# A graph convolution's row gather: SyncE fetches one tile of 96 row by row instead of one of 48

## The chip, the cores and the metric

The kernel runs on one core of a Trainium2 chip. The metric is the device time of one execution in microseconds, as a median of several executions. One further execution is recorded by the hardware profiler; its times are read from the trace, and recording can itself lengthen an execution.

## What is computed

The reference normalises 6250 rows of 256 numbers, runs a graph convolution of two layers over 100,000 edges, and then a feed-forward block. Cut to what matters:

```python
f = _layernorm(x)                                    # (6250, 256)
h = segment_sum(w[:, None] * (f @ W1)[src], dst) + b1
g = _leaky(concatenate([h, f[root]]))
g = _leaky(segment_sum(w[:, None] * (g @ W2)[src], dst) + b2)
x = x + _leaky(concatenate([g, h[root]]) @ Wl + bl)
# feed-forward: the 3124 rows with the highest router score get
y = gelu(_layernorm(x) @ w1 + fb1) @ w2 + fb2        # hidden width 1024
out = x + chosen * score * y
```

The edges come sorted by `dst`. `dst` is drawn as 6250 u^2, so low rows have many edges and high rows few. `src` is random, so each edge fetches a row of 1 KB from anywhere.

## The kernel before

**Tiles and loops.** The edges are cut into 784 tiles of 128 (two at the end are spare), 4 tiles make a group, 4 groups (q = 0 to 3) an iteration, and 49 iterations (NIT) a layer. They run from the last edge to the first. For each tile the 128 rows named by `src` are gathered from DRAM (`normed_rows` in the first layer, `conv_rows` in the second) into one slot of `ring`, one row for each partition. VectorE builds a selection matrix `S` (128 x 128) for each tile from `dst` and the weight, and TensorE multiplies `S` with the gathered rows and adds the four tiles of a group up in `ps_agg` (L716). VectorE adds the sum to the window of 128 target rows in `acc` (L1161). A group that crosses into a lower window is multiplied again with `S_more`.

**The layers.** Once a window is complete its next steps are placed behind the groups of an iteration: in the first layer transposes and the two products of the convolution, whose result is stored to `conv_rows`; in the second layer the last product, the layer norm and the feed-forward block (`ps_up` L865, `ps_dn` L854). The second layer's gathers start when all but a last part of `conv_rows` is stored.

**Who fetches the rows.** GpSimd issues one indirect DMA for each tile (L434). `ring` holds 8 groups, and before a group GpSimd waits for `group_used`, which VectorE counts up at L1188, so that it can be up to 8 groups ahead. One tile of every 48 is fetched by SyncE instead: in the iterations 3, 6, ... 48 (every `FAR_EVERY`-th, `by_sp`) the last tile of group `FAR_Q` = 1. That is `FARS` = 16 tiles a layer. SyncE's queue takes them in `far_tile`: it waits for `group_used`, so that the slot of the tile before the last is free (there are two slots of its own behind `ring`), loads 32 byte offsets of the table `far` into registers (L343), issues 32 DMAs of one row each (L348), and repeats this four times. After the first 32 rows it waits in `far_done` until the tile before has landed, and tells TensorE (`far_ready`, L355). TensorE waits for `far_ready` ahead of group 1 of every iteration, for the number of SyncE tiles up to there (`(it * 171) >> 9`, which is it / 3).

**Where the tile lies.** `wtab` holds a number for each group, from which TensorE takes the place of the group's last tile: a slot of `ring`, which alternates between two halves with the iteration, or one of the two SyncE slots. VectorE sets this table at the start and turns the halves around for the second layer (L1334 to L1336).

**Queues.** SyncE's queue has before the first layer the loads of x and the stores of `normed_rows`; between the layers the second load of x (L333) and a wait for the last part of `conv_rows`; after the second layer the stores of the result (L373).

Of the kernel before, what the change touches and what calls it, by code (L numbers as in the profile page):

```python
# [17 lines left out]
def gnn_ffn_kernel(nc, x, src, dst, edge_weight, W1, b1, W2, b2, Wl, bl, root_idx,  # L18
                   wr, br, fw1, fb1, fw2, fb2, out):
    f32, i32, i16, f32r, i8 = mybir.dt.float32, mybir.dt.int32, mybir.dt.int16, mybir.dt.float32r, mybir.dt.int8  # L20
    ALU, ACT, AX = mybir.AluOpType, mybir.ActivationFunctionType, mybir.AxisListType
# [10 lines left out]
    NW = -(-N // P)  # L32
# [4 lines left out]
    QG = 4  # L37
# [3 lines left out]
    NIT = -(-E // (RING * P))  # L41
# [4 lines left out]
    CR = NT // CH  # L46
    SPARE = NT - -(-E // P)
    RAWG = 8
    FAR_EVERY, FAR_Q = 3, 1
    FARS = (NIT - 1) // FAR_EVERY  # L50
    FAR_SLOTS = 2
    FAR_PASS = 32
    SBITS = 13
# [12 lines left out]
    CBITS = 6  # L66
# [7 lines left out]
    LOWEST = -3.0e38  # L74

    assert NT == CH * CR and NG == 2 * GR and CR == GR <= P and SPARE < TG and 96 < GR and E > 97 * CH * P
    assert NIT == FARS * FAR_EVERY + 1 and FARS % 2 == 0 and (NW + 1) << CBITS < 1 << SBITS and RAWG < FAR_EVERY * QG
    assert NIT == NW and NACC <= 1 << CBITS

    f_dram = nc.dram_tensor("normed_rows", (NPAD, D), f32).ap()  # L80
# [3 lines left out]
    with ctx:  # L84
        ctx.enter_context(nc.allow_non_contiguous_dma("small bias columns"))

        def sb(name, shape, dt=f32):
            return ctx.enter_context(nc.sbuf_tensor(name, shape, dt))
# [4 lines left out]
        def sem(name):  # L93
            return ctx.enter_context(nc.semaphore(name))
# [54 lines left out]
        lag = sb("lag", [1, 1], i32)  # L149
# [120 lines left out]
        far_loaded, far_table = sem("far_loaded"), sem("far_table")  # L270
        far_landed = [[sem(f"far_landed{l}_{b}") for b in range(FAR_SLOTS)] for l in L2]
        far_ready = [sem(f"far_ready{l}") for l in L2]
# [5 lines left out]
        def within(value, most, least=0):  # L278
            return nc.s_assert_within(value, least, most, skip_runtime_bounds_check_because="the tables it comes from hold clamped values")
# [24 lines left out]
        def _(sp):  # L304
# [32 lines left out]
            def far_tile(l, rows_of, n, b, before):  # L337

                k = within(sp.snap(n * -1 + (FARS - 1)), FARS - 1)
                if before is not None:  # L340
                    sp.wait_ge(group_used[l], n * (FAR_EVERY * QG) + 1)
                for c in range(P // FAR_PASS):
                    _, offsets = nc.values_load_multi_w_load_instructions(  # L343
                        bass.at_runtime_partition(far[0:1, c * FAR_PASS:(c + 1) * FAR_PASS], k), engines=(mybir.EngineType.SP,),
                        min_val=0, max_val=(N - 1) * D * 4, skip_runtime_bounds_check_because="the table holds clamped values")
                    for i in range(FAR_PASS):
                        p = c * FAR_PASS + i
                        sp.dma_start(ring[p:p + 1, SLOTS * TG + b, :].bitcast(i8), rows_of[ds(offsets[i], D * 4)].unsqueeze(0)).then_inc(far_landed[l][b], 16)  # L348
                    if c == 0 and before is not None:
                        far_done(l, 1 - b, before)  # L350
# [329 lines left out]
        def _(pe):  # L680
# [26 lines left out]
            extras, first, step = pe.alloc_register("pe_extras"), pe.alloc_register("pe_lag"), pe.alloc_register("pe_step")  # L707

            def sums(l, i, q, select, tile, last_tile=None):

                pe.wait_ge(acc_step[l], i + 1)
                to = flat(ps_agg[:, ds(i & 1, 1), 0:D])
                for t in range(TG):
                    at = within(pe.snap(tile + t), SLOTS * TG - 1) if last_tile is None or t < TG - 1 else last_tile
                    moving = flat(ring[:, ds(at, 1), :])
                    last = nc.tensor.matmul(to, select[:, t, :], moving, start=(t == 0), stop=(t == TG - 1))  # L716
                last.then_inc(mm_done[l], 1)

            def edge_group(l, it, q):

                v = within(pe.value_load(wtab[0:1, ds(it * -QG + ((NIT - 1) * QG + q), 1)]), (SLOTS * TG + FAR_SLOTS) << SBITS)
                e0 = within(pe.snap(extras), NG * NW)
                e1 = within(pe.snap(e0 + ((v >> CBITS) & ((1 << (SBITS - CBITS)) - 1))), NG * NW)
                last_tile = within(pe.snap(v >> SBITS), SLOTS * TG + FAR_SLOTS - 1) if q == FAR_Q else None
                tile = within(pe.snap(((it + l) & 1) * RING + q * TG), SLOTS * TG - TG)
                short = 16 * SPARE if q == QG - 1 else 0
                if l == 1:
                    pe.wait_ge(landed[1][q], (it >> 1) * LAND + (16 + (1 + NIT // 2) * LAND - short))
                    pe.wait_ge(landed[0][q], ((it + 1) >> 1) * LAND + ((NIT + 1) // 2 * LAND - short))
                    pe.wait_ge(patched[q], 1)  # L730
                else:
                    pe.wait_ge(landed[0][q], (it >> 1) * LAND + (LAND - short))
                    pe.wait_ge(landed[1][q], ((it + 1) >> 1) * LAND + 16)
                    pe.wait_ge(raw_first[q], 1)
                    pe.wait_ge(raw_second, ((it + 63) >> 6) + 1)
                if q == FAR_Q:
                    pe.wait_ge(far_ready[l], ((it * 171) >> 9) + 1)
                pe.wait_ge(s_ready[l], it * QG + (q + 1))
                sums(l, within(pe.snap(e0 + it * QG + q), NG * (NW + 1)), q, S[:, q, :, :], tile, last_tile)
                with pe.If(e0 < e1):  # L740
                    with pe.Fori(e0, e1) as e:
                        pe.wait_ge(more_ready[l], e + 1)
                        sums(l, within(pe.snap(e + it * QG + (q + 1)), NG * (NW + 1)), q, S_more, tile, last_tile)
                pe.reg_mov(extras, e1)

            def rounds(l, steps, stop, ahead_of_steps=None):

                pe.reg_mov(extras, 0)
                pe.reg_mov(step, 0)
                d = within(pe.snap(first), NIT, 1)  # L750
                with pe.Fori(0, d) as it:
                    for q in range(QG):
                        edge_group(l, it, q)
                if ahead_of_steps is not None:
                    ahead_of_steps()
                with pe.If(d < NIT):
                    with pe.Fori(d, NIT) as it:
                        s = within(pe.snap(step), NIT)
                        for q in range(QG):
                            edge_group(l, it, q)  # L760
                            steps[q](s)
                        pe.reg_mov(step, s + 1)
                done = within(pe.snap(step), NIT - 1)
                with pe.If(done < stop):
                    with pe.Fori(done, stop) as s:
                        for q in range(QG):
                            steps[q](s)
# [11 lines left out]
            pe.wait_ge(tables_ready, 1)  # L779
            pe.wait_ge(edges_kept, 3)  # L780
            pe.sem_inc(raw_second, 1)
            pe.reg_mov(first, within(pe.value_load(lag[0:1, 0:1]), NIT, 1))

            def turn_sums(l, s):

# [224 lines left out]
        def _(dve):  # L1010
            V = nc.vector
# [113 lines left out]
            last_tiles = wtab[0:1, :].rearrange("o (w q) -> o q w", q=QG)[:, FAR_Q, :]  # L1125
# [20 lines left out]
            first, step = dve.alloc_register("dve_lag"), dve.alloc_register("dve_step")  # L1146
# [24 lines left out]
            def first_selects(l):  # L1171

                for q in range(AHEAD):
                    select(s_ready[l], S[:, q, :, :], None, (NIT - 1) * RING + PADT + q * TG)
# [122 lines left out]
                    last = V.tensor_scalar(hot, near_src.bitcast(i32), zeros[:, 0:1], of, ALU.max, ALU.is_equal)  # L1297
                last.then_inc(near_ready, 1)

            dve.reg_mov(first, within(dve.value_load(lag[0:1, 0:1]), NIT, 1))  # L1300

            r = within(dve.value_load(rooti[0:1, 2:3]), N - 1)
            root_window, root_node = dve.alloc_register("root_window"), dve.alloc_register("root_node")
# [27 lines left out]
            other_half = float(RING << SBITS)  # L1331
            lk = Links(dve, far_chain, 4)
            for w in range(2):
                lk(V.tensor_scalar(last_tiles[:, w:NIT:2], last_tiles[:, w:NIT:2], other_half * (1 - 2 * w), None, ALU.add))  # L1334
            lk(V.tensor_scalar(last_tiles[:, 0:NIT - 1:2 * FAR_EVERY], last_tiles[:, 0:NIT - 1:2 * FAR_EVERY], -other_half, None, ALU.add))
            V.tensor_scalar(last_tiles[:, FAR_EVERY:NIT - 1:2 * FAR_EVERY], last_tiles[:, FAR_EVERY:NIT - 1:2 * FAR_EVERY], other_half, None, ALU.add).then_inc(far_table, 1)  # L1336
            first_selects(1)
            for q in range(QG):
                tiles = range(q * TG, min(q * TG + TG, FIRST_TILES))
# [76 lines left out]
            lk = Links(dve, sel_chain)  # L1416
# [85 lines left out]
```

## Time and profile before

| | us |
|---|---|
| median of 3 runs | 2071.56 (2065.41 to 2072.13) |
| span of the profiled execution | 2915.3 |
| TensorE busy in it | 1865.9 |
| GpSimd busy in it | 1474.9 |
| VectorE busy in it | 1169.0 |
| SyncE's rows, first and second layer | 1342.0 and 1360.0 |

The profiled execution is 1.41 times as long as the median run, so its rows can't be added up to the measured time without asking which of them the recording has lengthened. Register, branch, semaphore and DMA-issuing instructions don't count as busy; a DMA issued by GpSimd does. A row of the timeline gives the start, the duration, the engine (SPq is SyncE's queue), the line, the operation, and in brackets for how long the engine was idle before and what ended it; "issue" is a stretch in which it waited for nothing that the trace shows.

### The profile page before, as it was taken

Reading aid. Unit: us, or ns where it says so; the run is one execution under the profiler, and the core shown is the slowest. Engines: PE = TensorE matmul, PEld = TensorE weight load, DVE = VectorE, ACT = ScalarE, POOL = GpSimd, SP = SyncE. Lnnn points to the kernel's source line nnn. Section 1 sums busy time; section 2 is a strip of 40 time slices with the busy share of each in tenths; the row PEclk is TensorE's granted clock in tenths of the full one; section 3 lists DMA queues with packets and bytes.
Section 4 is the critical chain, followed back from the end, with each engine's and each line's share of the span. In section 5 each row is a group of like instructions: output and inputs, shape, how many; then the busy total and the mean of one; then the engine's idle time right before and its main releaser. Section 6 shows DMA issues by size and latency. Waiting matters only on the chain.

```text
span 2915.3 us, 49425 instructions
## 1 busy us (share of the span) xinstructions
PE 1865.9 (64%) x7011; PEld 1437.8 (49%) x7012; DVE 1169.0 (40%) x4136; ACT 369.1 (13%) x927; POOL 1474.9 (51%) x1571
## 2 busy tenths in 40 slices
PE   0465646655555556354637888886777686757687
PEld 0344535434443444333526666665666465645475
DVE  6543333332332332222324455444544434434356
ACT  4200000000000000000101111111111111111111
POOL 5455555554555554455344555555555554545430
PEclk9788778777776776767878889988988888978797
DMA  6422222222222322222432222222222222222212
GB/s 202 131 83 81 80 80 80 84 78 74 82 81 78 88 79 75 70 79 77 152 98 72 72 72 81 78 79 75 78 81 76 81 71 69 83 62 82 67 50 88
DMA packets 120873, 244.27 MB, mean 84 GB/s; under 512 B 32822, under 2 KB 71046, under 8 KB 120748
## 3 DMA queue, kind: packets, MB, share of 16 engines
q0 software_dynamic: 73664, 200.90, 24.0%
q1 hardware_dynamic: 35612, 32.02, 3.5%
q10 hardware_dynamic: 11472, 10.27, 1.1%
q14 instruction: 117, 0.96, 0.1%
q8 instruction: 8, 0.13, 0.0%
HBM read 223.42 MB, written 19.64 MB: 83 GB/s over the span
## 4 chain that ended last, share of the span: by engine, by line
SPq 53%; issue 35%; PE 5%; DVE 3%; DVEq 1%; another core or an unknown queue 1%; DMA 1%; ACT 1%; ACTq 0%
SPq L348 45%; SPq L343 7%; PE ps_agg L716 2%; PE ps_dn L854 1%; PE ps_up L865 1%; DVE fw2s L1062 1%; DVE S L1153 0%; ACT xs L480 0%; DVE ring L1442 0%; DMA normed_rows<-xs 0%; DVEq L1193 0%; PE ps_o L804 0%; DVE acc L1161 0%; PE ps_dn L852 0%
## 5 line engine op out<-in xcount | busy, mean ns | idle before, releaser
L716 PE MATMUL ps_agg<-ring,S 128*128 x3136 | 912.1, 440 | 677.0 <-SPq L355 320.3
L716 PEld LDWEIGHTS ps_agg<-ring,S 128*128 128x128 f32 x3136 | 669.1, 221 | 860.1 <-issue 757.8
L434 POOL DMA_INDIRECT ring<-conv_rows,idx x752 | 714.5, 950 | 632.4 <-DVEq L1188 424.2
L434 POOL DMA_INDIRECT ring<-normed_rows,idx x736 | 701.1, 953 | 631.7 <-DVEq L1188 426.7
L1153 DVE TENSOR_SCALAR S<-iota,dstc,wc 128x128 f32<-128x128 int16 x1584 | 454.9, 353 | 377.1 <-issue 360.3
L1161 DVE TENSOR_TENSOR acc<-acc,ps_agg x490 | 206.3, 421 | 893.4 <-PE ps_agg L716 478.4
L716 PE MATMUL ps_agg<-ring,S_more 128*128 x768 | 265.7, 506 | 254.6 <-DVE S_more L1153 150.0
L716 PEld LDWEIGHTS ps_agg<-ring,S_more 128*128 128x128 f32 x768 | 187.6, 254 | 321.3 <-issue 287.9
L854 PE MATMUL ps_dn<-fw2s,hT 128*128 128x256 f32 x848 | 232.7, 434 | 0.0
L854 PEld LDWEIGHTS ps_dn<-fw2s,hT 128*128 128x128 f32 x848 | 179.4, 218 | 49.5 <-issue 21.7
L865 PE MATMUL ps_up<-xnT,fw1s 128*128 128x256 f32 x800 | 195.0, 400 | 8.9 <-issue 7.1
L865 PEld LDWEIGHTS ps_up<-xnT,fw1s 128*128 128x128 f32 x800 | 160.7, 204 | 34.5 <-issue 8.1
L1153 DVE TENSOR_SCALAR S_more<-iota,dmore,wc 128x128 f32<-128x128 int16 x384 | 112.7, 365 | 41.2 <-issue 29.2
L522 ACT ACTIVATE stage<-acc 128x256 f32 (+1 forms) x98 | 40.8, 416 | 541.5 <-DVEq L1192 384.0
L532 ACT ACTIVATE xnT<-ps_t 128x256 f32<-128x256 f32 x49 | 18.8, 383 | 611.9 <-PE ps_t L789 480.2
L568 ACT ACTIVATE hT<-ps_up,fb1c 128x256 f32<-128x256 f32 (+1 forms) x212 | 81.9, 472 | 92.2 <-PE ps_up L865 48.6
L548 ACT ACTIVATE yT<-ps_h,b1c 128x128 f32<-128x128 f32 x98 | 30.6, 363 | 326.9 <-remote 245.6
L1143 DVE SCALAR_TENSOR_TENSOR zT<-yT 128x256 f32<-128x256 f32 x99 | 42.1, 425 | 73.9 <-issue 67.9
L789 PE MATMUL ps_t<-ident,stage 128*128 128x128 f32 x196 | 44.9, 317 | 32.4 <-issue 17.2
L804 PE MATMUL ps_o<-W2s,zT 128*128 128x256 f32 x196 | 64.5, 458 | 0.0
L604 ACT ACTIVATE xn<-rows,norm 128x256 f32<-128x256 f32 x48 | 28.8, 600 | 281.7 <-DVE norm L1377 151.0
L813 PEld LDWEIGHTS ps_h<-xnT,W1s 128*128 128x128 f32 x392 | 55.7, 205 | 4.1 <-ACT xnT L532 0.7
(248 smaller groups left out, 1077.2 us busy)
## 6 DMA issues: line engine op xcount, KB each, us to landing
ring<-normed_rows SPq DMA_DIRECT2D x2048, 1.0 KB
ring<-conv_rows SPq DMA_DIRECT2D x2048, 1.0 KB
ring<-conv_rows,idx POOLq DMA_INDIRECT x752
ring<-normed_rows,idx POOLq DMA_INDIRECT x736
conv_rows<-rows ACTq DMA_DIRECT2D x49, 128.0 KB
xs<-in_x SPq DMA_DIRECT2D x6, 640.0 KB
out_rows<-xs SPq DMA_DIRECT2D x3, 1024.0 KB
xs<-in_x SPq DMA_DIRECT2D x2, 1280.0 KB
```

The lines of the kernel that those rows point to most:

```text
L343: _, offsets = nc.values_load_multi_w_load_instructions(bass.at_runtime_partition(far[0:1, c * FAR_PASS:(c + 1) * FAR_PASS], k), engines=( ...
L348: sp.dma_start(ring[p:p + 1, SLOTS * TG + b, :].bitcast(i8), rows_of[ds(offsets[i], D * 4)].unsqueeze(0)).then_inc(far_landed[l][b], 16)
L434: pool.indirect_dma_start(out=ring[:, slot * TG + t, :], out_offset=None, in_=rows_of, in_offset=bass.IndirectOffsetOnAxis(ap=at, axis=0)) ...
L568: last = nc.scalar.activation(hT[:, b * HB + c, 0:tokens], ps_up[:, c, 0:tokens], ACT.Gelu_apprx_tanh, bias=fb1c[:, b * HB + c:b * HB + c ...
L716: last = nc.tensor.matmul(to, select[:, t, :], moving, start=(t == 0), stop=(t == TG - 1))
L789: last = nc.tensor.transpose(ps_t[:, k * P:(k + 1) * P], stage[:, k * P:(k + 1) * P], ident[:, :])
L804: last = nc.tensor.matmul(ps_o[:, 0:D], zT[:, k, :], W2s[:, k, :], start=False, stop=(k == KC - 1))
L813: last = nc.tensor.matmul(ps_h[:, c * P:(c + 1) * P], W1s[:, k, c * P:(c + 1) * P], aggT[:, k, :], start=(k == 0), stop=(k == KC - 1))
L854: last = nc.tensor.matmul(ps_dn[:, 0:D], hT[:, c, window * P:(window + 1) * P], fw2s[:, c, :], start=False, stop=(c == HC - 1))
L865: last = nc.tensor.matmul(ps_up[:, c, 0:tokens], fw1s[:, k, (b * HB + c) * P:(b * HB + c + 1) * P], of[:, k, :], start=(k == 0), stop=(k = ...
L1153: last = V.tensor_scalar(to[:, t, :], iota[:, 0:P], at, wc[:, ds(column, 1)], ALU.is_equal, ALU.mult)
L1161: V.tensor_tensor(to, to, flat(ps_agg[:, ds((i + 1) & 1, 1), 0:D]), op=ALU.add).then_inc(acc_step[l], 1)
```

## The change

`FAR_EVERY` goes from 3 to 6. SyncE has a tile in iterations 6, 12, ... 48 alone, 8 a layer, and GpSimd gathers those of 3, 9, ... 45 as it does all others. All SyncE tiles now lie in even iterations, so one table operation takes the place of two, and TensorE's count becomes it / 6.

```diff
-    FAR_EVERY, FAR_Q = 3, 1
+    FAR_EVERY, FAR_Q = 6, 1
     FARS = (NIT - 1) // FAR_EVERY
...
                 if q == FAR_Q:
-                    pe.wait_ge(far_ready[l], ((it * 171) >> 9) + 1)
+                    pe.wait_ge(far_ready[l], ((it * 171) >> 10) + 1)
...
-            pe.reg_mov(first, within(pe.value_load(lag[0:1, 0:1]), NIT, 1))
+            pe.reg_mov(first, pe.value_load(lag[0:1, 0:1], min_val=1, max_val=NIT))
...
-            dve.reg_mov(first, within(dve.value_load(lag[0:1, 0:1]), NIT, 1))
+            dve.reg_mov(first, dve.value_load(lag[0:1, 0:1], min_val=1, max_val=NIT))
...
-            lk(V.tensor_scalar(last_tiles[:, 0:NIT - 1:2 * FAR_EVERY], last_tiles[:, 0:NIT - 1:2 * FAR_EVERY], -other_half, None, ALU.add))
-            V.tensor_scalar(last_tiles[:, FAR_EVERY:NIT - 1:2 * FAR_EVERY], last_tiles[:, FAR_EVERY:NIT - 1:2 * FAR_EVERY], other_half, None, ALU.add).then_inc(far_table, 1)
+            V.tensor_scalar(last_tiles[:, 0:NIT - 1:FAR_EVERY], last_tiles[:, 0:NIT - 1:FAR_EVERY], -other_half, None, ALU.add).then_inc(far_table, 1)
```

GpSimd's row in the first layer, group 12 (iteration 3, q = 0) and the two groups behind it, before:

```order
L434 DMA ring<-normed_rows,idx 128x256 [waits group_used0]
L434 DMA ring<-normed_rows,idx 128x256 x3
L434 DMA ring<-normed_rows,idx 128x256 [waits group_used0]
L434 DMA ring<-normed_rows,idx 128x256 x2
L434 DMA ring<-normed_rows,idx 128x256 [waits group_used0]
L434 DMA ring<-normed_rows,idx 128x256 x3
```

And now:

```order
L434 DMA ring<-normed_rows,idx 128x256 [waits group_used0]
L434 DMA ring<-normed_rows,idx 128x256 x3
L434 DMA ring<-normed_rows,idx 128x256 [waits group_used0]
L434 DMA ring<-normed_rows,idx 128x256 x3
L434 DMA ring<-normed_rows,idx 128x256 [waits group_used0]
L434 DMA ring<-normed_rows,idx 128x256 x3
```

Group 13 has four gathers instead of three; so has group 1 of iterations 9, 15, ... 45, in both layers.

VectorE's row between the layers, where the table (in `acc`) is turned around, before:

```order
L1330 COPY root_in<-root_h 128x2
L1334 TENSOR_SCALAR acc<-acc 1x25
L1334 TENSOR_SCALAR acc<-acc 1x24
L1335 TENSOR_SCALAR acc<-acc 1x8
L1336 TENSOR_SCALAR acc<-acc 1x8
L1153 TENSOR_SCALAR S<-iota,dstc,wc 128x128 x8
```

And now:

```order
L1330 COPY root_in<-root_h 128x2
L1334 TENSOR_SCALAR acc<-acc 1x25
L1334 TENSOR_SCALAR acc<-acc 1x24
L1335 TENSOR_SCALAR acc<-acc 1x8
L1153 TENSOR_SCALAR S<-iota,dstc,wc 128x128 x8
```

One operation of 8 numbers is gone. SyncE's program reads the same; its loop over pairs of tiles runs three times a layer instead of seven.

## Rows read from the trace of the kernel before

**Rows 1.** The page: span, busy time, share of the span, instructions.
```profile
span 2915.3 us, 49425 instructions
PE 1865.9 (64%) x7011; PEld 1437.8 (49%) x7012; DVE 1169.0 (40%) x4136; ACT 369.1 (13%) x927; POOL 1474.9 (51%) x1571
```
**Rows 2.** The page: the chain that ended last, by engine and by line.
```profile
SPq 53%; issue 35%; PE 5%; DVE 3%; DVEq 1%; another core or an unknown queue 1%; DMA 1%; ACT 1%; ACTq 0%
SPq L348 45%; SPq L343 7%; PE ps_agg L716 2%; PE ps_dn L854 1%; PE ps_up L865 1%; DVE fw2s L1062 1%; DVE S L1153 0%; ACT xs L480 0%; DVE ring L1442 0%; DMA normed_rows<-xs 0%; DVEq L1193 0%; PE ps_o L804 0%; DVE acc L1161 0%; PE ps_dn L852 0%
```
**Rows 3.** The timeline of SyncE's queue: start us, us, what, count.
```profile
88.74 1342.04 SPq L348 DMA_DIRECT2D ring<-normed_rows  x2048
...
1459.51 1359.97 SPq L348 DMA_DIRECT2D ring<-conv_rows  x2048
```
**Rows 4.** The page's costliest groups: busy us, mean ns, idle before and what ended it.
```profile
L716 PE MATMUL ps_agg<-ring,S 128*128 x3136 | 912.1, 440 | 677.0 <-SPq L355 320.3
...
L434 POOL DMA_INDIRECT ring<-conv_rows,idx x752 | 714.5, 950 | 632.4 <-DVEq L1188 424.2
```
**Rows 5.** Line L355 alone: its instructions, and who waited for it (us, times).
```profile
L355 SPq EVENT_SEMAPHORE  x32: 3/17/698, 180.7 to 2820.5; - x32
...
  PE ps_agg L716: 320.3, 22
```
**Rows 6.** Line L348 from 110 to 118 us: ns min/median/max, first and last start.
```profile
L348 SPq DMA_DIRECT2D ring<-normed_rows x25: 224/225/225, 110.1 to 117.7; - x25
```
**Rows 7.** The chain in order of time, 200 to 330 us: start, us, what.
```profile
209.73 0.70 SPq L348
...
283.79 0.70 DVEq L1193
...
289.51 0.70 DVEq L1153
```
**Rows 8.** Line L343 over the whole span: ns min/median/max.
```profile
L343 SPq TENSOR_LOAD <-far x128: 4/2030/2488, 86.7 to 2801.1; - x128
```
**Rows 9.** The timeline of GpSimd, first gathers and the first layer's start.
```profile
17.27 0.94 POOL L434 DMA_INDIRECT ring<-in_x,idx  x1 [0.30 <-issue]
...
89.48 0.98 POOL L434 DMA_INDIRECT ring<-normed_rows,idx  x1 [6.57 <-DVEq L1188]
...
101.61 0.94 POOL L434 DMA_INDIRECT ring<-normed_rows,idx  x1 [2.32 <-DVEq L1188]
...
120.01 0.95 POOL L434 DMA_INDIRECT ring<-normed_rows,idx  x1 [13.70 <-DVEq L1188]
...
136.69 0.95 POOL L434 DMA_INDIRECT ring<-normed_rows,idx  x1 [6.99 <-DVEq L1188]
...
150.36 0.95 POOL L434 DMA_INDIRECT ring<-normed_rows,idx  x1 [5.14 <-DVEq L1188]
```
**Rows 10.** The timeline of GpSimd between the layers and at its last gather.
```profile
1445.30 0.95 POOL L434 DMA_INDIRECT ring<-conv_rows,idx_far  x1 [29.58 <-DMA conv_rows<-rows]
...
1501.92 0.94 POOL L434 DMA_INDIRECT ring<-conv_rows,idx  x1 [19.35 <-DVEq L1188]
...
1543.56 0.94 POOL L434 DMA_INDIRECT ring<-conv_rows,idx  x1 [3.58 <-DVEq L1188]
...
2808.55 0.95 POOL L434 DMA_INDIRECT ring<-conv_rows,idx  x1 [0.30 <-issue]
```
**Rows 11.** The timeline of TensorE: the last window is turned.
```profile
2844.99 0.44 PE L789 MATMUL ps_t<-ident,stage 128*128 128x128 f32 x2 [3.73 <-ACT stage L522]
```
**Rows 12.** Stretches of both layers: us, busy of PE, PEld, DVE, ACT, POOL, PEclk, DMA share, GB/s.
```profile
200.00:1400.00 1200.00, 675.77 (x2385) 505.55 (x2385) 372.07 (x1188) 76.54 (x213) 635.42 (x668) 0.74 0.28 79
1520.00:2800.00 1280.00, 957.50 (x3761) 757.97 (x3762) 583.11 (x2162) 210.34 (x547) 680.57 (x717) 0.86 0.26 75
```
**Rows 13.** Groups of instructions from 1520 to 2800 us: busy us, mean ns, idle before.
```profile
L716 PE MATMUL ps_agg<-ring,S_more 128*128 x376 | 128.1, 500 | 124.0 <-DVE S_more L1153 85.5 <-issue 23.3 <-DVE acc L1161 14.7
```

More of the change, by code:

```diff
@@ L76, in gnn_ffn_kernel @@
     assert NT == CH * CR and NG == 2 * GR and CR == GR <= P and SPARE < TG and 96 < GR and E > 97 * CH * P
-    assert NIT == FARS * FAR_EVERY + 1 and FARS % 2 == 0 and (NW + 1) << CBITS < 1 << SBITS and RAWG < FAR_EVERY * QG
+    assert FAR_EVERY % 2 == 0 and NIT == FARS * FAR_EVERY + 1 and FARS % 2 == 0 and (NW + 1) << CBITS < 1 << SBITS and RAWG < FAR_EVERY * QG
     assert NIT == NW and NACC <= 1 << CBITS
```

## The prediction

> **What bounds the kernel now.** I read the time first. The profiled execution spans 2915.3 us [rows 1], 1.41 times the median of 2071.56 us. So the first question is which parts of the trace hold for a run that isn't recorded, and the change acts on exactly the part that doesn't.
>
> The chain that ended last is SyncE's queue for 53% of the span, 45% of it at L348, where rows are fetched one by one [rows 2]. The queue's timeline says the same: 2048 rows in 1342.0 us in the first layer and 1360.0 us in the second [rows 3], which is 0.655 and 0.664 us a row and 84 us a tile, or 28 us for each of the three iterations that share one. TensorE waits for the handover of these tiles (L355) 22 times, 320.3 us in all [rows 4, 5]. Taken at its word, the profile calls for halving SyncE's work.
>
> Now the same row where nothing else runs. From 110.1 to 117.7 us 25 rows were issued, at 224 to 225 ns each [rows 6]: 7.6 us over 24 steps, 0.317 us a row. The rest of the 0.655 us comes in pieces of 0.70 us, and these stand on VectorE's queue too, in front of instructions that have nothing to do with SyncE [rows 7]. I read them as the recording's own cost, which falls on engines with many small instructions. An unrecorded tile is then 128 x 0.317 = 40.6 us and four table loads at L343, at most 2.03 us each [rows 8], together about 49 us.
>
> GpSimd shows no such stretching. One gather is 0.94 us with 0.30 us before it while the chip is nearly idle [rows 9], and a mean of 950 ns over 752 gathers at the height of the kernel [rows 4]. That is 1.25 us a tile, 15.67 tiles an iteration and 19.6 us an iteration, or 58.8 us for three, against SyncE's 49. Without the recording GpSimd is the later one.
>
> The total checks this. GpSimd starts on the first layer's stored rows at 89.5 us [rows 9]. From there the layers have 736 and 766 gathers, 1502 x 1.25 = 1877.5 us. After the last gather, at 2809.5 us [rows 10], TensorE was behind in the profiled run; without a backlog I put about 15 us until the last window is turned, and from there to the end it is 2915.3 - 2845.0 = 70.3 us [rows 11], so 85 us. Between the layers the profile has 29.6 us [rows 10], with TensorE behind by about a dozen groups' work; without a backlog, landing, the last sums and one store of a window leave about 9 us (my estimate). Sum: 89.5 + 1877.5 + 9 + 85 = 2061 us if GpSimd never waits otherwise. The waits at the start of the layers (2.3 + 13.7 + 7.0 + 5.1 us, and 19.4 us after the gathers ahead [rows 9, 10]) would make it 2109. The measured 2071.56 lies between. So **GpSimd issues gathers nearly all the time in the unrecorded run**, and with half of these start waits taken as real a gather costs (2071.6 - 183.5 - 24) / 1502 = 1.24 us, with all of them 1.225 us. I take 1.23.
>
> **The change, part by part.**
>
> SyncE: 16 tiles in all instead of 32, so 2048 rows and 64 loads go. It waited about 58.8 - 49 = 10 us in each cycle of three iterations; now it waits 117.6 - 49 = 69 us of six. Nobody waits for it in either, so the unrecorded gain is zero. In the recorded run the gain is large, see the end.
>
> GpSimd: the tiles of iterations 3, 9, 15, ... 45 come back to it, 8 per layer, 16 gathers in all. Price 16 x 1.23 = 19.7 us if all lie on the path. The cover: a gather is hidden where GpSimd stands before a full ring anyway. In the first layer the added gather of iteration 3 is such a one: its group is issued from 136.69 us, and two groups on GpSimd idles 5.14 us, to 150.36 [rows 9]. In the second layer it idles 3.58 us right behind that group, to 1543.56 [rows 10]. That leaves 14. The second layer needs a closer look, since TensorE has the feed-forward network too. From 1520 to 2800 us it was busy 957.5 us at a mean clock of 0.86, beside 717 gathers, which is 45.8 iterations [rows 12]: 20.9 us an iteration, 18.0 us at full clock. To this come waits for the second selection matrix of groups that cross a window, 85.5 us or 1.9 us an iteration [rows 13], and the window crossings are densest early, where dst is sparse. So early in the second layer TensorE needs 20 us or more, GpSimd 19.6, and the ring stays full; later TensorE is faster and GpSimd counts. I take one further gather (iteration 9) as hidden: 13 x 1.23 = 16.0 us. In the first layer TensorE needs 675.8 x 0.74 / 42.6 = 11.7 us an iteration [rows 12], far below 19.6, and all 7 remaining count.
>
> The bounds of one gather: 0.94 us (if the gap before it were nothing) and 1.25 us, so 13 to 16 gathers give 12 to 20 us.
>
> VectorE: one short table operation less (L1336) and half the width of another, once; two register checks more on VectorE and TensorE, once each. Less than 1 us, off the path. The first of the remaining gathers in a SyncE group adds 32 to its semaphore; 16 of these become ordinary. The gathers show one duration, mean 950 ns against 0.94 us in the idle stretch [rows 4, 9], so there is at most 16 x 0.1 us in it. That all tiles now have one parity only saves the table one operation: a slot outside the ring is used either way.
>
> First tiles of a layer: SyncE's first tile can be 3 iterations later than now. It starts at 88.7 us [rows 3], is complete about 49 us later and is handed over after the first 32 rows of the next (2.0 + 32 x 0.317 = 12 us), at about 150 us. TensorE needs it in iteration 3, about that time, while GpSimd is kept back by the ring until 136.7 us. A few us of relief are possible, and they fall in the stretch where GpSimd is ahead. I count nothing.
>
> **A rule weighed.** The windows show the 16 DMA engines busy for 0.28 and 0.26 of the time in the two layers [rows 12]; 1.41 times as dense that is under 0.4. The Trainium skill, DMA: Bandwidth & Descriptors, section "Issuing engines are not separate DMA queues", says that spreading transfers over issuing engines saves only the time of issuing, usually small beside the transfer. By this rule it hardly matters who issues a tile, and the time would stay at 2072. The rows speak against its last part here: issuing is what GpSimd does all the time, and the transfers have room.
>
> **The rivals.**
>
> A, the forecast: GpSimd's gathers count in the first layer and most of the second, 2071.6 + 16.0 = 2087.6 us. Range 2083 to 2092.
>
> B, the second layer is paced by TensorE throughout. 18.0 + 1.9 us is as near to 19.6 as this can be told, and what it starts with as backlog (a ring of 8 groups, 39 us) takes most of the layer to work off. Then only the first layer's 7 count: 7 x 1.23 = 8.6 us, 2080.2 us. Against it: the sum of above leaves at most 10 to 20 us for all waits of GpSimd.
>
> C, no change: the added gathers are hidden in both layers, by shared transfers as in the rule or by a ring that is full in the first layer as well. 2072 us. The 11.7 us of TensorE speak against it.
>
> D, faster: SyncE sets the pace without the recording too. Place: the wait on far_ready in every third iteration. It decides from the point where a tile takes longer than three iterations, 3 x (2071.6 - 183.5) / 98 = 57.8 us. I have 49 us from rows of an idle stretch; rows with all engines busy could truly cost 0.39 us, which would do. GpSimd's gather would then be cheaper than 1.23 us unrecorded; with half of its 0.30 us gap, 1.10 us, the first layer would fall to 49 x 15.83 x 1.10 = 853 us while TensorE held the second at its 19.3 us: 183.5 + 853 + 946 = 1982 us. For it: the chain, and a constant gap that may be partly the recording's. Against it: the 0.317 us, and that SyncE's long pieces are also on other queues.
>
> **Chances and range.** A 0.52, B 0.24, C 0.14 (of it 0.04 for shared transfers), D 0.10. What this kernel's measurement can tell from no change is about 0.3%, 6.2 us. A and most of B lie beyond it: slower 0.76. C and the low edge of B: 0.16. Faster 0.08, since a weak D would be within 0.3%. The range has to hold A and B and the upper part of C: 2073 to 2094.
>
> **What would show it.** In the profile of the changed kernel SyncE's 1024 rows a layer take far less than the layer, its line leaves the head of the chain, and TensorE's waits for L355 shrink from 320 us to under 30. The recorded span should fall, to about 2300 us (90 + 50 x 20.5 in the first layer, 50 in between, some 22.5 us x 49 with recording in the second, 75), although the unrecorded time grows. GpSimd shows 16 gathers more at the same 950 ns, and in the first layer few waits for VectorE's L1188 after the start. If GpSimd still waits for L1188 in most groups of the second layer, B is right. If the time falls by more than 1%, the 49 us of a tile is wrong.

## The result and the profile after

| | us |
|---|---|
| before, median of 5 runs | 2071.56 (2065.41 to 2076.97) |
| after, median of 5 runs | 2085.53 (2080.90 to 2089.00) |
| ratio, with 95% interval | 1.0071 (1.0049 to 1.0093) |
| span of the profiled execution, before and after | 2915.3 and 2078.8 |

The changed kernel is 14.0 us slower, and its profiled execution is 837 us shorter. Both were forecast, the first closely, the second too small.

The page of the kernel after, to be held against [rows 1, 2 and 4]: span, busy time, the chain by engine and by line, and the costliest groups.

```profile
span 2078.8 us, 45164 instructions
PE 1660.8 (80%) x7011; PEld 1321.1 (64%) x7012; DVE 1158.5 (56%) x4135; ACT 376.1 (18%) x927; POOL 1499.4 (72%) x1587
...
PE 30%; POOL 30%; issue 19%; DVE 13%; DVEq 5%; DMA 2%; ACT 1%; ACTq 0%; POOLq 0%
...
L716 PE MATMUL ps_agg<-ring,S 128*128 x3136 | 842.2, 416 | 331.3 <-issue 80.9
...
L434 POOL DMA_INDIRECT ring<-conv_rows,idx x760 | 731.3, 962 | 237.1 <-issue 226.4
L434 POOL DMA_INDIRECT ring<-normed_rows,idx x744 | 708.9, 953 | 244.5 <-issue 218.2
```

SyncE's queue is gone from the chain; GpSimd (its gathers at L434) and TensorE are its largest parts, 30% each. Before a gather GpSimd now idles 0.30 us and hardly ever more: of 237.1 us ahead of the second layer's 760 gathers 226.4 are "issue". TensorE's wait for the handover of SyncE's tiles, 320.3 us in [rows 4, 5], is this (line L355, its instructions and who waited for it; and SyncE's queue, as in [rows 3]):

```profile
L355 SPq EVENT_SEMAPHORE  x16: 17/17/17, 127.7 to 1812.0; - x16
...
  PE ps_agg L716: 2.6, 1
```
```profile
65.89 756.65 SPq L348 DMA_DIRECT2D ring<-normed_rows  x1024
...
1034.97 775.50 SPq L348 DMA_DIRECT2D ring<-conv_rows  x1024
```

Now the point at which the forecast had to choose, whether the recorded 2915 us say anything about the kernel before. A kernel that differs from it by two bounded register loads alone (experiment 4 below; 2069.18 us against 2070.71) was recorded too. Its page (span, busy time, chain by engine), its line L348, and its SyncE queue:

```profile
span 2064.7 us, 49429 instructions
PE 1657.4 (80%) x7011; PEld 1317.3 (64%) x7012; DVE 1156.8 (56%) x4136; ACT 376.0 (18%) x927; POOL 1483.9 (72%) x1571
...
PE 29%; POOL 28%; issue 19%; DVE 14%; DVEq 6%; DMA 2%; ACT 1%; ACTq 0%; POOLq 0%
```
```profile
L348 SPq DMA_DIRECT2D ring<-normed_rows x2048: 224/225/306, 65.9 to 933.2; - x187
```
```profile
65.87 867.51 SPq L348 DMA_DIRECT2D ring<-normed_rows  x2048
...
1026.21 890.44 SPq L348 DMA_DIRECT2D ring<-conv_rows  x2048
```

All 2048 rows of the first layer lie between 224 and 306 ns (to 308 ns in the second). None of SyncE's rows was held up by 0.70 us, although the recording has as many instructions as the recording of [rows 1]. Its span is 2.2 us below the 2066.87 us of the same execution. I take this for the kernel before as its timed runs have it, and compare the change with this recording from here on.

**Where the time went.** GpSimd's timeline in that kernel, at the end of the first layer, the start of the second and the end:

```profile
1004.59 0.95 POOL L434 DMA_INDIRECT ring<-normed_rows,idx  x1 [0.30 <-issue]
1007.45 0.94 POOL L434 DMA_INDIRECT ring<-conv_rows,idx_far  x1 [1.92 <-DMA conv_rows<-rows]
...
1987.15 1.00 POOL L434 DMA_INDIRECT ring<-conv_rows,idx  x1 [0.31 <-issue]
```

The same rows after:

```profile
1013.86 0.95 POOL L434 DMA_INDIRECT ring<-normed_rows,idx  x1 [0.30 <-issue]
1015.71 0.94 POOL L434 DMA_INDIRECT ring<-conv_rows,idx_far  x1 [0.91 <-DMA conv_rows<-rows]
...
2000.43 0.99 POOL L434 DMA_INDIRECT ring<-conv_rows,idx  x1 [0.30 <-issue]
```

Both start on the stored rows at 68.2 to 68.3 us. The first layer's last gather comes 9.3 us later, the gap between the layers is 1.0 us shorter, the second layer takes 984.7 instead of 979.7 us, 5.0 more, and the stretch behind the last gather 78.4 instead of 77.6. That is 9.3 - 1.0 + 5.0 + 0.8 = 14.1 us, the difference of the spans. Eight gathers are 8 x 1.25 = 10.0 us, so 0.7 us are hidden in the first layer and 5.0 in the second. Where those are shows line L434 from 1050 to 1350 us, the idle time of GpSimd before its gathers (us in total, times), first in the kernel before (with bounded registers), then after:

```profile
L434 POOL DMA_INDIRECT ring<-conv_rows,idx x229: 940/946/1399, 1050.2 to 1349.8; - x115
...
  issue: 65.6, 215
  DVEq L1188: 15.0, 14
```
```profile
L434 POOL DMA_INDIRECT ring<-conv_rows,idx x233: 940/946/1389, 1049.5 to 1349.5; - x117
...
  issue: 68.0, 223
  DVEq L1188: 8.6, 10
```

Early in the second layer GpSimd waited 15.0 us for the ring (L1188), 14 times; with four gathers more in that stretch it waits 8.6 us, 10 times. Each of these waits holds the 0.30 us that pass before every gather; without them it is 10.8 and 5.6 us, and the 5.2 us between them are the 5.0 that are hidden. These waits stand there for TensorE. In the chain that ended last line L434 has 45% from 100 to 1000 us and 26% from 1350 to 1980 us, but is not among the lines of 1.2% and more from 1050 to 1350 us, where TensorE's lines lead. TensorE was busy 93% of that stretch in the kernel before and 92% of the stretch behind it, with a granted clock of 0.98 and 0.99 (1050 to 1350 and 1350 to 1980 us; columns as in [rows 12]):

```profile
1050.00:1350.00 300.00, 279.98 (x1254) 231.25 (x1254) 198.58 (x738) 69.13 (x176) 219.56 (x229) 0.98 0.36 103
1350.00:1980.00 630.00, 581.09 (x2622) 482.81 (x2620) 396.79 (x1491) 154.79 (x392) 478.51 (x498) 0.99 0.37 106
```

### The profile page after: what moved, and what is told of

The parts are those of the page before. It is cut to its first block, busy times and chain, and to the rows that moved or that the text cites. A ratio compares the mean times of both kernels' runs of the same rounds, so it can differ in the third digit from the quotient of the medians.

```text
span 2078.8 us, 45164 instructions
## 1 busy us (share of the span) xinstructions
PE 1660.8 (80%) x7011; PEld 1321.1 (64%) x7012; DVE 1158.5 (56%) x4135; ACT 376.1 (18%) x927; POOL 1499.4 (72%) x1587
## 4 chain that ended last, share of the span: by engine, by line
PE 30%; POOL 30%; issue 19%; DVE 13%; DVEq 5%; DMA 2%; ACT 1%; ACTq 0%; POOLq 0%
POOL ring L434 30%; PE ps_agg L716 17%; PE ps_dn L854 5%; DVE S L1153 3%; PE ps_up L865 3%; DMA ring<-normed_rows,idx 1%; DVE acc L1161 1%; DVE S_more L1153 1%; PE ps_o L804 1%; PE ps_dn L852 1%; DVEq L1193 1%; DVEq L1161 1%; DVE fw2s L1062 1%; PE ps_o L898 1%; DVEq L1153 1%
## 5 line engine op out<-in xcount | busy, mean ns | idle before, releaser
L716 PE MATMUL ps_agg<-ring,S 128*128 x3136 | 842.2, 416 | 331.3 <-issue 80.9
L716 PEld LDWEIGHTS ps_agg<-ring,S 128*128 128x128 f32 x3136 | 628.8, 207 | 486.7 <-issue 397.5
L434 POOL DMA_INDIRECT ring<-conv_rows,idx x760 | 731.3, 962 | 237.1 <-issue 226.4
L434 POOL DMA_INDIRECT ring<-normed_rows,idx x744 | 708.9, 953 | 244.5 <-issue 218.2
L1153 DVE TENSOR_SCALAR S<-iota,dstc,wc 128x128 f32<-128x128 int16 x1584 | 447.0, 359 | 179.7 <-issue 148.7
L716 PE MATMUL ps_agg<-ring,S_more 128*128 x768 | 195.0, 399 | 49.0 <-DVE S_more L1153 26.3
L854 PE MATMUL ps_dn<-fw2s,hT 128*128 128x256 f32 x848 | 210.0, 402 | 0.0
L716 PEld LDWEIGHTS ps_agg<-ring,S_more 128*128 128x128 f32 x768 | 148.5, 199 | 90.7 <-issue 70.3
L854 PEld LDWEIGHTS ps_dn<-fw2s,hT 128*128 128x128 f32 x848 | 163.3, 198 | 39.8 <-issue 18.9
L865 PE MATMUL ps_up<-xnT,fw1s 128*128 128x256 f32 x800 | 185.3, 385 | 0.9 <-ACT hT L568 0.9
L813 PE MATMUL ps_h<-xnT,W1s 128*128 128x128 f32 x392 | 52.4, 277 | 0.5 <-ACT xnT L532 0.5
## 6 DMA issues: line engine op xcount, KB each, us to landing
xs<-in_x SPq DMA_DIRECT2D x2, 1280.0 KB, 14.1
```

What stands on the lines that cost most here:

```text
L434: pool.indirect_dma_start(out=ring[:, slot * TG + t, :], out_offset=None, in_=rows_of, in_offset=bass.IndirectOffsetOnAxis(ap=at, axis=0)) ...
L813: last = nc.tensor.matmul(ps_h[:, c * P:(c + 1) * P], W1s[:, k, c * P:(c + 1) * P], aggT[:, k, :], start=(k == 0), stop=(k == KC - 1))
L854: last = nc.tensor.matmul(ps_dn[:, 0:D], hT[:, c, window * P:(window + 1) * P], fw2s[:, c, :], start=False, stop=(c == HC - 1))
L865: last = nc.tensor.matmul(ps_up[:, c, 0:tokens], fw1s[:, k, (b * HB + c) * P:(b * HB + c + 1) * P], of[:, k, :], start=(k == 0), stop=(k = ...
L1153: last = V.tensor_scalar(to[:, t, :], iota[:, 0:P], at, wc[:, ds(column, 1)], ALU.is_equal, ALU.mult)
```

## The experiments

My theory: GpSimd's gathers set the pace in both layers, at 1.25 us each, less what GpSimd waits for the ring anyway; SyncE's rows cost nothing as long as a tile takes less than three iterations. The rivals: SyncE's rows matter as well, by traffic or at the first tiles of a layer, so that halving them gave something back; or TensorE alone paces the second layer; or something done once makes the difference. Each ratio is to runs of the kernel before on the same chip.

### 1: take the 16 added gathers out again

```diff
+                    left_out = l in (0, 1) and q == FAR_Q and it % 6 == 3
-                    for t in range(TG - 1 if by_sp else TG):
+                    for t in range(TG - 1 if by_sp or left_out else TG):
...
-                                                in_offset=...).then_inc(landed[slot // QG][q], 32 if by_sp and t == 0 else 16)
+                                                in_offset=...).then_inc(landed[slot // QG][q], 32 if (by_sp or left_out) and t == 0 else 16)
```

> The changed kernel with the 16 gathers that it gave back to GpSimd left out: the last tile of group 1 in iterations 3, 9, ... 45 of both layers is not fetched, and TensorE multiplies what the slot held before (so those edges are summed wrongly; everything else runs). GpSimd then has as many gathers as before the change and SyncE half the rows. Theory 1, GpSimd's gathers set the pace and SyncE's rows cost nothing: the time of the kernel before, 2072 us within 0.3%, 13 to 16 us below the changed kernel. Theory 2, the loss is smaller than 16 x 1.25 = 20 us because halving SyncE's rows also gave something back (less traffic, earlier first tiles): 2065 us or less, faster than the kernel before by 6 us.

Measured: 2068.75 us, ratio 0.9992 (0.9983 to 1.0001). The whole loss is in the 16 gathers, and nothing that is done once makes it. SyncE works half as much here as in the kernel before, and that gives at most 0.2%.

### 2 and 3: SyncE's tiles by one DMA, in the kernel before and after

The DMA fetches 128 neighbouring rows, so the sums are wrong; the wait in `far_done` counts one DMA a tile instead of 128.

```diff
-                for c in range(P // FAR_PASS):
-                    _, offsets = nc.values_load_multi_w_load_instructions(...)
-                    for i in range(FAR_PASS):
-                        p = c * FAR_PASS + i
-                        sp.dma_start(ring[p:p + 1, SLOTS * TG + b, :].bitcast(i8), rows_of[ds(offsets[i], D * 4)].unsqueeze(0)).then_inc(far_landed[l][b], 16)
-                    if c == 0 and before is not None:
-                        far_done(l, 1 - b, before)
+                sp.dma_start(ring[:, SLOTS * TG + b, :], (f_dram, t2_dram)[l][2 * P:3 * P, :]).then_inc(far_landed[l][b], 16)
+                if before is not None:
+                    far_done(l, 1 - b, before)
```

> The kernel before with each of SyncE's 32 tiles fetched by one DMA of 128 neighbouring rows instead of 128 DMAs of one row (other rows, so those edges are summed wrongly; as many bytes). It takes away SyncE's issuing of 4096 rows and their recording. Theory 1: same as before, 2072 us within 0.3%, and the recorded span, 2915 us before, falls to the same 2072 us or so. Theory 2 (SyncE's rows hold the kernel before back somewhere, at the first tiles of a layer or by traffic): 2052 to 2066 us. The rival of a SyncE that sets the pace: 2000 us or less.

> The changed kernel with each of SyncE's 16 tiles fetched by one DMA of 128 neighbouring rows (other rows, so those edges are summed wrongly). Theory 1: same as the changed kernel, 2086 us within 0.3%. Theory 2: 3 us or more below it.

Measured: the kernel before so edited 2069.30 us, ratio 0.9991 (0.9982 to 0.9999); the changed kernel so edited 2083.23 us, ratio 1.0067 (1.0055 to 1.0079), beside 1.0071 for the changed kernel itself. Taking SyncE's 4096 rows away (2048 in the changed kernel) moves nothing, and the difference between the two stays. SyncE's rows cost the others under 0.2%. The recorded span of experiment 2 is 2069.2 us, as expected, but experiment 4 has such a span with all its rows, so their number isn't what made the recording long.

### 4: the register loads alone

```diff
-            pe.reg_mov(first, within(pe.value_load(lag[0:1, 0:1]), NIT, 1))
+            pe.reg_mov(first, pe.value_load(lag[0:1, 0:1], min_val=1, max_val=NIT))
```

and the same for VectorE.

> The kernel before with only the two register loads written with bounds, as the change has them. Both theories: 2072 us, within 0.1%.

Measured: 2069.18 us, ratio 0.9994 (0.9986 to 1.0003). It costs nothing. The unexpected part is its recording, shown above: 2064.7 us where the kernel before had 2915.3 us. The kernel before itself was not recorded a second time, and all the other recordings have the bounded loads too. So it isn't shown whether its two unbounded loads had a part in the long recording; in the timed runs they have none.

### 5 and 6: the added gathers of one layer at a time

The edit of experiment 1 with `l in (0,)` and with `l in (1,)`.

> The changed kernel with the 8 added gathers of the first layer left out (those edges are summed from what the slot held), the second layer's kept. By the traces the first layer's gathers end 9.3 us later after the change and the second layer's take 5.0 us more. Theory 1, each added gather costs 1.25 us less what GpSimd waited for the ring anyway, and those waits lie in the second layer: 9 to 10 us below the changed kernel, about 4 us above the kernel before. Rival, the loss is spread evenly or comes from something done once: 7 us below, 7 above.

> The changed kernel with the 8 added gathers of the second layer left out (those edges are summed from what the slot held), the first layer's kept. Theory 1: 4 to 5 us below the changed kernel, 9 to 10 us above the kernel before. Rival: 7 us below, 7 above. If TensorE alone paced the second layer: 0 below.

Measured: without those of the first layer 2077.48 us, ratio 1.0033 (1.0022 to 1.0045), by the ratio 7 us above the kernel before; without those of the second 2081.20 us, ratio 1.0048 (1.0034 to 1.0062), 10 us above. Experiment 5 missed the 4 us that my theory had for it and stands at the rival's 7; experiment 6 came out as the theory had it. So both layers pay, and the second pays more than the single pair of traces had told me. GpSimd's timelines of the recordings with 0 or 8 added gathers a layer (experiments 4, 1, 2, 5, and the changed kernel, 3, 6 in the first layer; 4, 1, 2, 6, and the changed kernel, 3, 5 in the second) say how much (from the start of the ninth group's first gather to that of the last gather in the first layer, and from the first to the last gather of the second, us):

| | first layer | second layer |
|---|---|---|
| without the added gathers | 936.4, 936.8, 939.4, 939.4 | 979.7, 978.8, 981.3, 979.9 |
| with them | 945.6, 945.3, 949.5 | 984.7, 987.7, 988.2 |
| difference of the means | 8.8 | 6.9 |

Of 10.0 us in each, 1.2 are hidden in the first layer and 3.1 in the second; one execution differs from another by up to 4 us a layer. The intervals of experiments 5 and 6 overlap, and 8.8 and 6.9 us lie closer together than single executions do, so that the first layer pays more is likely and not shown.

### 7 and 9: other shares for SyncE

`FAR_EVERY` = 4 (TensorE counts `it >> 2`) and 12 (`(it * 171) >> 11`), from the changed kernel.

> SyncE gathers one tile of 64: FAR_EVERY = 4, 12 tiles a layer, GpSimd has 8 gathers more than before the change in all, 8 fewer than after it. Theory 1: 8 x 1.25 us less some 3 us of waits, 6 to 8 us above the kernel before. A SyncE that matters would make it faster than the kernel before or the same.

> SyncE gathers one tile of 192: FAR_EVERY = 12, 4 tiles a layer, GpSimd has 24 gathers more than before the change in all. Theory 1: 24 x 1.25 = 30 us less the 5 to 7 us that GpSimd waited for the ring at the start of the second layer: 22 to 26 us above the kernel before. If the waits hid half of every added gather: 15 us.

Measured: 2077.78 us, ratio 1.0034 (1.0022 to 1.0047), and 2097.60 us, ratio 1.0116 (1.0099 to 1.0133). By the ratios 8, 16 and 24 gathers more cost 7.0, 14.7 and 24.0 us, which is 0.88, 0.92 and 1.00 us a gather. The rise lies within the intervals (4.6 to 9.7 us for the 8, 20.5 to 27.6 for the 24). The timelines of the second layer have it taking 981.1, 986.9 (the mean above) and 991.0 us with 4, 8 and 12 gathers more, against 979.9 without. Of 5.0, 10.0 and 15.0 us 3.8, 3.1 and 3.9 are hidden. That points to a fixed amount, which is used up first, so that what comes on top costs nearly its full 1.25 us; but single executions differ by as much, and it isn't shown.

### 8: a SyncE that has too much

`FAR_EVERY` = 2 (TensorE counts `it >> 1`; the assertion on `RAWG` allows equality).

> SyncE gathers one tile of 32: FAR_EVERY = 2, 24 tiles a layer, 16 gathers fewer for GpSimd in all. Two iterations of GpSimd are 38.7 us then and a SyncE tile costs 49 us (128 x 0.317 + 4 x 2.03). Theory 1: SyncE sets the pace, 24 x 49 us = 1176 us a layer against about 940, so 2450 to 2600 us, with TensorE waiting for far_ready in nearly every second iteration. If SyncE's tile were cheap (under 38 us), 2072 - 16 = 2056 us.

Measured: 2681.08 us, ratio 1.2947 (1.2927 to 1.2966), above the 2450 to 2600 us expected. Its line L355, and the queue's timeline:

```profile
L355 SPq EVENT_SEMAPHORE  x48: 17/17/17, 127.7 to 2593.2; - x48
...
  PE ps_agg L716: 813.9, 48
```
```profile
65.84 1248.47 SPq L348 DMA_DIRECT2D ring<-normed_rows  x3072
...
1345.36 1246.77 SPq L348 DMA_DIRECT2D ring<-conv_rows  x3072
```

24 tiles in 1248.5 us are 52.0 us a tile, where I had 49. TensorE waits for every one of the 48, 813.9 us in all. This is what a SyncE-paced kernel looks like, and it is the picture of [rows 2 to 5]: in that recording a tile took 84 us, and 32 x (84 - 58.8) = 806 us on top of 2071.6 are 2878 us, near its 2915.3 us.

### 10, 11 and 12: where SyncE begins to count

The kernel before (with bounded registers), with the first rows of each pass fetched a second time into unused memory: 16, 32 and 8 rows a tile (below, 16). Line numbers in this part are those of the kernel so edited, 1 to 4 more than elsewhere.

```diff
+    unused = nc.dram_tensor("unused_rows", (P, D), f32).ap()
...
                         sp.dma_start(ring[p:p + 1, SLOTS * TG + b, :].bitcast(i8), rows_of[ds(offsets[i], D * 4)].unsqueeze(0)).then_inc(far_landed[l][b], 16)
+                        if i < 4:
+                            at = b * (P // 2) + c * (P // 8) + i
+                            sp.dma_start(unused[at:at + 1, :].bitcast(i8), rows_of[ds(offsets[i], D * 4)].unsqueeze(0)).then_inc(far_landed[l][b], 16)
...
-                sp.wait_ge(far_landed[l][b], tiles * (16 * P))
+                sp.wait_ge(far_landed[l][b], tiles * (16 * (P + 16)))
```

> The kernel before with 16 rows of each SyncE tile fetched twice, the second time to unused memory, so that a tile costs SyncE 52.0 + 16 x 0.32 = 57 us instead of 52.0. Three iterations of GpSimd are 58.8 us. Theory 1, SyncE has 6.7 us of room for each tile and nothing is lost inside it: within 0.3% of the kernel before. If SyncE's time counts in part: 5 us or more above.

> The same with 32 rows fetched twice: a tile costs SyncE about 62 us, more than the 58.8 us. Theory 1: now SyncE sets the pace, 32 x (62 - 58.8) = 100 us, less what the ring and the start of a layer give (some 40 us): 60 to 110 us above the kernel before, with TensorE waiting for far_ready.

> The kernel before with 8 rows of each SyncE tile fetched twice, the second time to unused memory. In the run with 16 such rows a tile took SyncE 63.2 us instead of 52.0, so one of them costs 0.70 us and 8 cost 5.6: 57.6 us a tile, just under the 58.8 us of three iterations. Theory 1, SyncE's time costs nothing up to there: within 0.3% of the kernel before. If it counts in part (a tile handed over later makes TensorE late now and then): 5 us or more above.

Measured, 16 rows: 2220.19 us, ratio 1.0701 (1.0685 to 1.0716); 32 rows: 2608.89 us, ratio 1.2574 (1.2557 to 1.2592); 8 rows: 2078.34 us, ratio 1.0025 (1.0017 to 1.0034). The first two missed what I expected (nothing, and 60 to 110 us), because an added row is dearer than one into `ring`. The two lines of the kernel with 16 (the row into `ring`, the row into memory; ns min/median/max, first and last start):

```profile
L349 SPq DMA_DIRECT2D ring<-normed_rows x2048: 218/219/383, 65.9 to 1077.3; - x187
```
```profile
L352 SPq DMA_DIRECT2D unused_rows<-normed_rows x256: 497/498/642, 66.3 to 1068.1; - x128
```

16 tiles in 1011.4 us are 63.2 us a tile (63.7 in the second layer). With that the sum comes out: 32 x (63.2 - 58.8) = 141 us, measured 147.5. With 32 rows the queue took from 65.9 to 1277.6 us, 75.7 us a tile: 32 x (75.7 - 58.8) = 541 us, measured 536. This is bookkeeping and not a forecast, since the tile's time is read from the same run; and the 147.5 us lie only in part within the layers, which take 63 and 47 us more by GpSimd's timeline, while the gap between them and the stretch behind the last gather take about 20 us more each.

The kernel with 8 such rows was meant to have 57.6 us a tile and to stand just inside. Its own row of the same kind, and what SyncE's queue waited for the ring in it and in the kernel before (experiment 4):

```profile
L349 SPq DMA_DIRECT2D ring<-normed_rows x2048: 224/225/389, 65.9 to 996.0; - x187
```
```profile
SPq L344 <- DVEq L1192: 0.6, 1, 0.6
```
```profile
SPq L343 <- DVEq L1188: 100.7, 17, 9.5
```

16 tiles in 930.1 us are 58.1 us a tile, and the queue that had 100.7 us to spare has 0.6. So this kernel stands on the edge and not inside it, and loses 5 us. Both of my expectations fit that, "within 0.3%" and "5 us or more". TensorE waits for the handover there 11 times, 140.1 us in all, yet before these products (L720 here, L716 elsewhere) it idles 327.4 us where the kernel before has 316.2: nearly all of it is time in which it would have waited for something else. The kernel before, at 52.0, has 6.8 us of room; from where in it a tile begins to cost was not measured.

## Why the prediction was right

**What bounds the kernel.** Right, and experiments 1 and 2 show it: with the 16 gathers out the time is back, and with SyncE's 4096 issues out nothing moves. The recorded profile named the wrong engine. The step that turned it around was the stretch of [rows 6], 0.317 us a row and 225 ns for each: in the undisturbed recording the median row has these 225 ns too, and none is longer than 308.

**Why [rows 7] stand there.** Here my reading went too far. I took the pieces of 0.70 us as what recording costs on engines with many small instructions. The kernel of experiment 8 has 53,692 instructions in its recording, more than the 49,425 of [rows 1], and its span is 2680.7 us at a timed median of 2681.08 us. The same execution took 2682.80 us. So recording such a kernel costs nearly nothing, and that one recording was disturbed by something that I can't name. Setting those pieces aside was right all the same.

**The price of a gather.** 1.23 us forecast, 1.25 us measured: GpSimd starts one every 1.25 us in both layers of the undisturbed recordings. The price had been pushed down by fixed parts that the disturbed recording made too long, 183.5 us in the forecast: the start at 89.5 us is at 68.2, the gap between the layers is 1.6 us beyond a gather's 1.25 instead of 9, and behind the last gather's end there are 76.6 instead of 85 us, together 146.4. The time beyond 1.249 us a gather is 18.4 us in the first layer and 24.2 in the second, 42.6 in all, close to the 47.5 us of waits that I had read off the two starts, but it isn't the same thing. Added up over the timeline, the waits for the ring are 12.1 and 10.8 us (without the usual 0.30 us each), 22.9 in all, and the rest is nearly all gathers that took longer than 0.946 us, 19.4 us. With the 42.6 the recording's span comes out: 146.4 + 42.6 + 1502 x 1.249 = 2065 us.

**How many are hidden.** One in the first layer and two in the second, 3 x 1.23 = 3.7 us, were forecast; the means of the timelines have 1.2 and 3.1 us, 4.3 in all. So 20.0 - 4.3 = 15.7 us should be lost, the forecast has 16.0, and the timed medians say 14.0, 10 to 19 by the interval. For the second layer the reason was right as well: early in it the ring stays full for TensorE, later it doesn't. For the first layer only the size was: the wait of 5.14 us behind iteration 3's group [rows 9], under which I hid its gather, belongs to the disturbed recording. In the undisturbed ones GpSimd stands 10.5 us before group 11 and 1.1 us before group 13, with the change as without it, and what is hidden comes from small waits all over the layer: from 100 to 1000 us those for the ring are 9.9 us in 27 pieces before and 8.2 us in 24 after. That part was luck.

**SyncE's tile.** 49 us forecast, 52.0 measured. The four loads take 2.08 instead of 2.03 us, and about 3 us go to the steps between passes and tiles. The room is 6.8 instead of 10 us. It changes nothing here; 6 us more for a tile cost the first 5 us (experiment 12), and 11 us more cost 147 (experiment 10).

**The rivals.** A TensorE that paces the second layer throughout (B) falls with experiment 5, which has added gathers in the second layer alone: they cost 7 us, 5 to 9 by the interval, and 6.9 by the timelines. But TensorE is nearer than a small rival, busy 92 to 93% of that layer, and early in it, it does set the pace. No change (C) falls with the result itself, and shared DMA engines as its cause with experiments 7 and 9, where the same bytes take the longer the more of them GpSimd issues. Faster (D) falls with experiment 2. By the skill's rule that I weighed (the Trainium skill, DMA: Bandwidth & Descriptors, "Issuing engines are not separate DMA queues") who issues would hardly have mattered; here it mattered by the issue time, 1.25 us a tile, since GpSimd does little else in the layers. The rule's other half, that the transfers run on the same 16 DMA engines whoever starts them, fits the runs: these are busy 0.36 to 0.41 of the time before and after the change, 0.41 in the first layer, a little above the 0.4 that I had put as its upper end.

**The recorded span.** About 2300 us forecast, 2078.8 measured; the terms that I gave add up to 2343. The step that failed is the stretching "with recording", carried over into a recording that has none. The second layer takes 985 us instead of 22.5 x 49 = 1103, the first 946 instead of 50 x 20.5 = 1025, the gap 2 instead of 50 and the start 68 instead of 90.

**Slips without effect.** In D the second layer has 19.3 us an iteration where the two terms before it, 18.0 and 1.9, give 19.9; D would then be 2012 instead of 1982 us. And the 0.76 for slower is all of A and B, so the low edge of B can't be in the 0.16 as well.

## What to carry to other kernels

When the profiled span is far from the timed median, the chain of waits describes an execution unlike the timed ones. Take an operation's length from a stretch in which it runs alone, compare spread and median with the busy stretches, and ask which engine would be last with that length.

Work shared between two issuing engines costs what it costs on the engine that sets the pace, and next to nothing on the other up to an edge: here up to 1.25 us for each tile on GpSimd, and under 0.2% in all for 52.0 us a tile on SyncE. The edge is near the 58.8 us in which GpSimd gets through three iterations: at 58.1 us a tile 5 us are lost, and beyond it each microsecond of a tile is paid about in full, 32 times.

One in 48 is thus near the best split. By my estimate GpSimd could be relieved by no more than (58.8 - 52.0) / 52.0 of a tile every three iterations, 0.13 x 32 x 1.25 = 5 us in all, and the 5 us that are lost at the edge would take that back. Letting ScalarE, busy 18% of the time, issue rows as well was not tried.

## What was unexpected in the hardware

One recording of a kernel was 41% longer than its runs, with SyncE's and VectorE's queues held up in pieces of 0.70 us [rows 7], while the recordings of the thirteen others, of kernels that differ little from it, have spans 2 to 3 us below the time of the same execution.

A DMA of one row of 1 KB from memory to memory kept SyncE 498 ns, against 225 ns for the same row into `ring`, and the next row behind it took 0.37 instead of 0.22 us. By the queue's totals one added row costs 0.70 us (16 a tile) to 0.76 us (8 a tile), where 0.32 us had been expected.
